# Two adaLN layers on eight cores: a new order of ScalarE and VectorE work in the scan, bf16 gate products, and a hidden product one expert earlier

## The chip, the cores and the metric

The kernel runs as one program on the 8 NeuronCores of one Trainium2 chip. Each core takes one batch element (4 of them) and computes both layers' mixers for all 1024 tokens; in the last layer each core of a pair finishes its own 512 tokens. The cores do not talk to each other. The metric is the device time of the slowest core, in microseconds. Engines: PE (TensorE, matrix products), DVE (VectorE), ACT (ScalarE), POOL (GpSimd), SP (SyncE, which only issues transfers here).

## What is computed

Two transformer-like layers, each with a mixer and a feed-forward part, both behind a layer norm with a learned modulation. The first mixer is a selective scan over 1024 steps with 32 heads (state 64 x 64), rotated B and C vectors, and a gated output; the second part of layer 0 is an attention of 8 heads whose values and outputs are chosen from 8 experts by a sigmoid gate. Layer 1 has a causal attention of 16 heads and then a small transformer block whose feed-forward part is a mixture of 8 experts, two per token.

```python
h = a_t * h + g_t * Bx + b_t * prevBx            # scan, per head; Bx = x_t outer B_t
y = einsum('bhpn,bhn->bhp', h, C_t)
...
gates = softmax(xf @ gW + gb)                    # last part: top 2 of 8 experts
h = relu(einsum('nd,edf->enf', xf, W1) + b1[:, None, :])
y = einsum('enf,efd->end', h, W2) + b2[:, None, :]
out = einsum('ne,end->nd', w, y)
```

## The kernel before

All tensors are held transposed (channels on the 128 partitions, tokens along the row) and nearly everything stays on chip. Each engine's program is a hand-written sequence; the only order between engines is semaphores, one step per named instruction (`Steps`, `.upto(name, round)`). Whoever stands behind a waiting instruction on the same engine waits too.

**Scan** (`scan_pe_chunks`, `scan_act`, `scan_dve_chunks`, `scan_pool`): 16 rounds, one pair of heads each, 8 chunks of 128 tokens per round. The next round's "front" (angles, rotated B and C, weighed x, decays) is woven into the present one. In a round PE transposes rotated B in two halves (T0, T1, L734), forms the angle sums of the next round (theta, L683 to L685), masked decay exponents for two chunks at a time (E0 to E3, L744 and L750, bank 4), the projection of the previous round (L820), chunk states (S0, S1, L773), B times C (G0 to G3, L761, bank 5), the output (Y0 to Y3, L789 to L798), the tokens of x (L709) and the decays (L717). ACT copies the transposes (`btok`, L950), takes the exponential of E (`pairs`, M0 to M3, L955), copies rotated C into blocks (`blocks`, C00 to C11, L964, four chunks at a time), and computes sine and cosine (`angles`, L917 to L920), SiLU of z (L975) and a square (L991). DVE multiplies G by M (`weigh`, Gm0 to Gm3, L1136), runs the chunk recurrence (`state`, H0 to H6, L1150, L1152), the rotations (`rotate_b`, `rotate_c`, L1113, L1115), `weigh_xw` and `weigh_xq` (L1097) and the gate (L1159). POOL finishes the rotations (L558 for B, L573 for the two halves of C), weighs x once more (L565), makes Cdec (L590) and sums squares (L599).

ACT's order in a round before, with POOL's C halves awaited in `blocks`:

```python
btok(0)
blocks(0)
btok(1)
pairs(0)
if ahead:
    angles()
```

**Gates of the expert attention** (`gate_step`, `turn_pe`, `turn_act`): DVE finds the best expert per head and token in eight steps (add, reciprocal, max, equality, priority, max2, hot, gm; L2014 to L2030). PE turns the one-hot gates (L1988, 64 rows) and the best gate values (L1991, 8 rows at partition 64) by f32 products with the identity into banks 6 and 7; ACT copies them to `hotT` (bf16) and `gT` (f32) (L2000). The order of the first items behind is written out in `OPENING`: `turn0 x100 x110 x141 x150 qk0 ...`; `x` items are score tiles whose maximum DVE takes (L1899), `qk` is a query/key product of three partial products (L683 to L685), split by ACT (L1699, L1700) and DVE (L1883, L1886).

**Expert outputs** (end of `att_pe` and `att_dve`): for 4 head pairs, one step for the best gate (e = -1: product L1634 of `gwide` and `gT`, 8 rows) and 8 steps for the experts (product L1636 of `wide` and `hotT`, bf16). DVE multiplies (L1957), PE projects the product of the step before (L1647).

**Last experts** (`moe_pe`, `moe_act`, `moe_dve`): `hidden(e)` is two products (L2315), ACT's ReLU follows (L2363); `weights(e)` spreads a token's weight by four transposes (L2322), DVE multiplies (L2423), `outputs(e)` accumulates two products (L2329). `hidden`'s h0 and h1 and the weights' step wB are in one semaphore `fh_pe`. PE's order: the gate logits, `hidden(0)`, a wait for DVE's choice of experts, the transposes T (L2341), `weights(0)`, b2 (L2346), then per expert `hidden(e + 1)`, `weights(e + 1)`, `outputs(e)`.

Of the kernel before, what the change touches and what calls it, by code (L numbers as in the profile page):

```python
# [23 lines left out]
T = 1024  # L24
P = 128
# [15 lines left out]
FF = 256  # L41
FH, FD = 16, 8
NEG = -1.0e30
EPS = 1e-5
# [63 lines left out]
def adaln_kernel(nc, A, out, parts_dram):  # L108
# [5 lines left out]
    with ctx:  # L114
# [148 lines left out]
        g_x, gates = (cv.take(NT * 8, NE) for _ in range(2))  # L263
        g_m, g_p = cv.take(NT * 8), cv.take(NT * 8)

        hotT = Carve(arena[0:NE * 8], cv.at + NT * 8 * NE)
        hotT.at = cv.at
        g_e = cv.take(NT * 8, NE)
        hotT = hotT.take(T, dtype=BF16, parts=NE * 8)

        at_wide = cv.at
        wide = cv.take(4, NE, P, dtype=BF16, parts=NE * 8)
        cv.at = at_wide
        gT, gwide = (cv.take(*n, parts=P)[NE * 8:NE * 8 + 8] for n in ((T,), (4, P)))
        cv.at = place + 4 * T + 2 * T + T + 8 * T
# [87 lines left out]
        so_pe = steps("so_pe", ["out"])  # L363
        sb_act = steps("sb_act", ["T0", "C00", "C01", "T1", "M0", "silu", "M1", "C10", "C11", "M2", "M3"])
        sq_act = steps("sq_act", ["sq"])
        sb_dve = steps("sb_dve", ["H0", "H1", "Gm0", "H2", "H3", "H4", "Gm1", "Gm2", "u0", "H5", "H6", "Gm3", "u1"])
        sb_pool = steps("sb_pool", ["Cdec"])
# [6 lines left out]
        gt_pe = steps("gt_pe", ["gates", "turned"])  # L374
        gt_act = steps("gt_act", ["exp", "hot", "best"])
        gt_pool = steps("gt_pool", ["ones", "best", "wide0", "wide1", "wide2", "wide3"])
        GATE_STEPS = ["add", "gate", "max", "eq", "prio", "max2", "hot", "gm"]
# [24 lines left out]
        fe_in = sem("fe_in")  # L402
        fh_pe = steps("fh_pe", ["h0", "h1", "wB"])
        fe_pe = steps("fe_pe", ["y"])
# [449 lines left out]
        def scan_act(act):  # L854
# [87 lines left out]
            def chunks(r, p, par, ahead, more=True):  # L942
# [23 lines left out]

                btok(0)
                blocks(0)
                btok(1)
                pairs(0)  # L970
                if ahead:
# [156 lines left out]
        def scan_dve_chunks(dve, r, p, par, ahead):  # L1128
# [42 lines left out]
            if ahead:  # L1171
                rotate_b()
            state(4)
            weigh(1)
            if ahead:
# [308 lines left out]
        def att_pe(pe, moe):  # L1484
# [137 lines left out]
            if moe:  # L1622
# [3 lines left out]
                for n in range(NOUT + 1):  # L1626
                    if n < NOUT:
                        r, e = OUT_STEPS[n]
                        if n >= 2:
                            pe.wait_ge(*mf_dve.upto(f"w{n - 2}"))  # L1630
                        for i, t in enumerate((slice(0, HALF), slice(HALF, T))):
                            o = bank(2 + 2 * (n % 2) + i)
                            if e < 0:
                                last = mm(o, gwide[:, r], gT[:, t], start=True, stop=True)  # L1634
                            else:
                                last = mm(o, wide[:, r, e], hotT[:, t], start=True, stop=True)  # L1636
                        last.then_inc(*mf_pe.step(f"g{n}"))
# [120 lines left out]
        def att_pool(pool, moe):  # L1758

            S = mo if moe else at  # L1760
            if moe:
                pool.wait_ge(*sf_dve.upto("x1"))
                pool.memset(KB[HD:KR].bitcast(F32), 1.0).then_inc(*gt_pool.step("ones"))
                pool.wait_ge(*gt_pool.upto("ones"))
                best = slice(NE * 8, NE * 8 + 8)
                pool.tensor_tensor(gwide.rearrange("r q (h k) -> r (q h) k", h=2),
                                   ident[best, best].unsqueeze(2).to_broadcast([8, 8, HD]),
                                   one_col[best].unsqueeze(2).to_broadcast([8, 8, HD]), ALU.mult
                                   ).then_inc(*gt_pool.step("best"))
                pool.wait_ge(*gt_pool.upto("best"))  # L1770
                for r in range(2):
                    rest_of_weights(pool, S, r)

            SELECTORS_AFTER = [step for step in FIRST[moe] if by_pool(*step)][:4]
# [204 lines left out]
        def turn_pe(pe):  # L1979

            pe.wait_ge(*gt_dve.upto("hot"))
            for at in (6, 7):
                _, name, r = TURNS[True]["turn", at, 0, None]
                if name:
                    pe.wait_ge(*mo.m_dve.upto(name, r))
            for c in range(NT):
                o = bank(6 + c // 4)[:, P * (c % 4):P * (c % 4) + P]
                mm(o[0:NE * 8], g_x[:, 8 * c:8 * c + 8].rearrange("t h e -> t (h e)"), ident, start=True, stop=True)  # L1988
            for c in range(NT):
                o = bank(6 + c // 4)[:, P * (c % 4):P * (c % 4) + P]  # L1990
# [17 lines left out]
        def gate_step(dve, at):  # L2008

            U = [P, NT * 8, NE]  # L2010
            name = GATE_STEPS[at]
            if name == "add":
                dve.wait_ge(*gt_act.upto("exp"))
                last = dve.tensor_scalar(g_e, g_e, 1.0, None, ALU.add)  # L2014
            else:
                dve.wait_ge(*gt_dve.upto(GATE_STEPS[at - 1]))
# [292 lines left out]
        def moe_pe(pe):  # L2309
# [7 lines left out]
            def weights(e, par):  # L2317
# [3 lines left out]
                for c in range(QT):  # L2321
                    last = pe.transpose(bank(4 + par)[:, P * c:P * c + P], we[par][:, c:c + 1].to_broadcast([P, P]), ident)  # L2322
                last.then_inc(*fh_pe.step("wB"))

# [41 lines left out]
        def moe_dve(dve):  # L2366
# [46 lines left out]
            def weights(e, par):  # L2413

                dve.wait_ge(*fh_pe.upto("wB", e - 2))
                dve.tensor_copy(we[par], wgt[:, :, e]).then_inc(*fw_dve.step("we"))

            def weigh(e, par):

                dve.wait_ge(*fh_pe.upto("wB", e))  # L2420
                for f in range(2):
# [296 lines left out]
```

## Time and profile before

| | |
|---|---|
| median of 3 runs | 1319.35 us (1313.5 to 1322.06) |
| the profiled execution | 1319.38 us, span 1317.8 us on the slowest core (core 5) |
| other cores, span | 1303.2 to 1317.6 us |
| busy share of the span | PE 87%, DVE 66%, ACT 51%, POOL 47% |

Core 5 by stretches (us from the span's start):

| stretch | what | PE busy | DVE busy | ACT busy | POOL busy | granted clock |
|---|---|---|---|---|---|---|
| 65 to 410 | scan, 16 rounds | 327.71 | 276.92 | 232.80 | 192.61 | 0.99 |
| 410 to 470 | norm, gates, opening | 40.32 | 39.17 | 23.01 | 29.31 | 0.81 |
| 470 to 656 | expert attention | 169.06 | 143.51 | 80.66 | 123.71 | 0.97 |
| 656 to 752 | expert outputs | 88.58 | 46.15 | 2.57 | 1.40 | 0.96 |
| 752 to 1058 | causal attention | 278.61 | 202.84 | 187.72 | 209.97 | 0.94 |
| 1058 to 1264 | last attention | 165.03 | 104.47 | 98.01 | 14.58 | 0.76 |
| 1264 to 1318 | last experts, norm | 42.19 | 16.77 | 14.43 | 0.00 | 0.85 |

In a timeline row the number behind the start is how long the group ran; in brackets stands the idle time of the engine before it and what the profile takes to have ended it.

### The profile page before, as it was taken

How to read it: one execution, taken by the hardware profiler on the slowest of the kernel's cores; microseconds unless marked ns; L12 is line 12 of the kernel's file. 1: busy time of each engine (PE TensorE's matmuls, PEld its weight loads, DVE VectorE, ACT ScalarE, POOL GpSimd, SP SyncE). 2: the span in 40 equal slices, each digit the busy share in tenths (PEclk: the TensorE clock that was granted, in tenths of full speed). 3: DMA queues.
4: the chain of work that ended last, by engine and by line, in shares of the span. 5: the costliest groups of instructions: out<-in, count | busy, mean ns of one | idle time of the engine just before them, and what ended most of it. 6: DMA issues, size and time to landing. Idle time of an engine off the chain costs nothing.

```text
span 1317.8 us, 21105 instructions; the slowest of 8 cores (1303.2 to 1317.8 us)
## 1 busy us (share of the span) xinstructions
PE 1150.4 (87%) x5844; PEld 647.2 (49%) x5844; DVE 869.9 (66%) x1320; ACT 674.9 (51%) x940; POOL 619.8 (47%) x646
## 2 busy tenths in 40 slices
PE   5699999999996778989999869999999987898777
PEld 2277777777773545545423246555555432121133
DVE  4768887888873877878644466776777626677122
ACT  4666767676755433453400146666666422466622
POOL 7755565656552657768300007888777640000000
PEclk8889999999999889999989969999999886688969
DMA  5000000000001000100000000000000020000000
GB/s 177 8 2 4 3 4 3 3 3 3 3 3 42 1 0 22 52 2 1 1 16 28 16 6 8 7 3 6 7 7 1 1 78 0 1 1 1 1 1 8
DMA packets 8750, 17.62 MB, mean 13 GB/s; under 512 B 3200, under 2 KB 5120, under 8 KB 8128
## 3 DMA queue, kind: packets, MB, share of 16 engines
q1 hardware_dynamic: 8640, 16.27, 4.1%
q8 instruction: 54, 0.88, 0.3%
q14 instruction: 56, 0.46, 0.1%
HBM read 15.81 MB, written 0.46 MB: 12 GB/s over the span
## 4 chain that ended last, share of the span: by engine, by line
PE 56%; DVE 15%; ACT 12%; issue 11%; POOL 4%; DVEq 0%; DMA 0%; ACTq 0%; POOLq 0%; SPq 0%
PE PS L1592 6%; PE PS L1647 5%; PE PS L1544 4%; PE PS L1564 4%; PE PS L1565 3%; PE PS L2141 3%; PE PS L2163 2%; PE PS L683 2%; DVE arena L1113 2%; PE PS L2127 2%; PE PS L1604 2%; ACT arena L964 2%; PE PS L685 2%; PE PS L684 2%; DVE arena L1899 2%
## 5 line engine op out<-in xcount | busy, mean ns | idle before, releaser
L1737 ACT ACTIVATE arena<-PS 128x1024 f32<-128x1024 f32 (+3 forms) x192 | 124.1, 649 | 195.7 <-PE PS L1565 119.1
L1832 POOL TENSOR_TENSOR arena<-arena 128x896 f32<-128x896 f32 (+6 forms) x154 | 198.3, 1293 | 11.9 <-ACT arena L1737 11.4
L1899 DVE TENSOR_REDUCE arena<-PS 128x1 f32<-128x512 f32 (+3 forms) x288 | 146.8, 550 | 57.3 <-PE PS L1547 40.0
L1592 PE MATMUL PS<-arena 128*64 128x512 f32 (+3 forms) x576 | 114.8, 505 | 3.4 <-POOL arena L1813 2.5
L1564 PE MATMUL PS<-QA,KA 128*128 128x512 f32 (+3 forms) x288 | 112.7, 397 | 3.1 <-DVE QB L1867 2.9
L1813 POOL TENSOR_SCALAR_AFFINE_SELECT arena<-arena 128x128 f32<-128x128 f32 x128 | 47.1, 370 | 132.4 <-ACT arena L1737 132.2
L1544 PE MATMUL PS<-KA,QA 128*128 128x512 f32 (+3 forms) x288 | 97.6, 401 | 10.3 <-ACT QA L1708 5.5
L2276 DVE TENSOR_REDUCE arena<-PS 128x1 f32<-128x512 f32 x128 | 82.5, 685 | 34.2 <-PE PS L2141 33.0
L1565 PE MATMUL PS<-QB,KB 72*128 72x512 f32 (+3 forms) x288 | 102.1, 356 | 0.0
L2090 POOL TENSOR_TENSOR arena<-arena 128x512 f32<-128x512 f32 x4 | 5.1, 1268 | 180.1 <-ACT arena L2212 180.1
L558 POOL TENSOR_TENSOR arena<-arena 128x1024 f32<-128x1024 f32 x16 | 37.8, 2363 | 98.9 <-DVE arena L1115 98.9
L2231 ACT ACTIVATE arena<-PS 128x1024 f32<-128x1024 f32 x64 | 64.4, 1024 | 31.0 <-PE PS L2152 30.5
L1544 PEld LDWEIGHTS PS<-KA,QA 128*128 128x128 f32 x288 | 54.8, 199 | 46.3 <-issue 42.8
L1564 PEld LDWEIGHTS PS<-QA,KA 128*128 128x128 f32 x288 | 57.1, 198 | 41.0 <-issue 37.5
L1957 DVE TENSOR_TENSOR arena<-arena,PS 128x1024 f32<-128x1024 f32 x36 | 43.6, 1220 | 44.9 <-PE PS L1636 36.9
L761 PE MATMUL PS<-arena 128*128 128x256 f32 x256 | 69.8, 396 | 1.4 <-ACT arena L964 1.0
L1647 PE MATMUL PS<-arena 128*128 128x512 f32 x128 | 64.9, 632 | 3.9 <-DVE arena L1957 3.9
L2141 PE MATMUL PS<-arena,scan_w 64*128 64x512 bf16 x128 | 51.8, 472 | 16.9 <-DVE arena L2276 16.8
L1113 DVE SCALAR_TENSOR_TENSOR arena<-arena,small 128x1024 f32<-128x1024 f32 x32 | 53.5, 1672 | 9.3 <-PE PS L750 8.3
L1150 DVE SCALAR_TENSOR_TENSOR arena<-arena,PS 64x64 f32<-64x64 f32 x192 | 53.5, 279 | 8.3 <-PE PS L773 1.4
L1565 PEld LDWEIGHTS PS<-QB,KB 72*128 72x128 f32 x288 | 56.5, 196 | 4.4
L573 POOL TENSOR_TENSOR arena<-arena 128x512 f32<-128x512 f32 x32 | 40.0, 1271 | 37.7 <-DVE arena L1115 37.7
(343 smaller groups left out, 2765.9 us busy)
## 6 DMA issues: line engine op xcount, KB each, us to landing
scan_w<-in_proj SPq DMA_DIRECT2D x3, 1024.0 KB, 13.4
arena<-in_moe_v SPq DMA_DIRECT2D x4, 512.0 KB, 4.4
arena<-in_moe_out SPq DMA_DIRECT2D x4, 512.0 KB, 5.4
scan_w<-in_ffn_experts SPq DMA_DIRECT2D x1, 2048.0 KB, 11.3
scan_w<-in_scan_out SPq DMA_DIRECT2D x1, 1024.0 KB, 18.1
arena<-in_att_qk SPq DMA_DIRECT2D x8, 128.0 KB, 2.1
arena<-in_mod SPq DMA_DIRECT2D x1, 768.0 KB, 8.1
xT<-in_x SPq DMA_DIRECT2D x1, 512.0 KB, 4.6
```

Of the source, the lines that this page charges most:

```text
L761: last = mm(bank(5)[:, 2 * P * k:2 * P * k + 2 * P], Bro[par][:, P * c:P * c + P], Cblk[:, c].rearrange("n h t -> n (h t)"), start=True, s ...
L1113: dve.scalar_tensor_tensor(dst, BCn[k], cols[:, k, bass.ts(p, 1)], cos_t, ALU.add, ALU.mult).then_inc(*sa_dve.step(name + "1"))
L1544: last = mm(B[:, 0:k1 - k0], QA[:, par, h, P * i:P * i + P], KA[:, par, h, k0:k1], start=True, stop=not diag, skip_group_check=True)
L1564: mm(o, KA[:, par, h, P * j:P * j + P], QA[:, par, h, q0:q1], start=True, stop=False, skip_group_check=True)
L1565: last = mm(o, KB[0:KR, par, h, P * j:P * j + P], QB[0:KR, par, h, q0:q1], start=False, stop=not (diag and moe), skip_group_check=True)
L1592: last = mm(bank(i)[64 * h:64 * h + 64, q0 - HALF * i:q1 - HALF * i], V1[:, par, j, h, :], Pq[:, j % 2, h, q0:q1], start=(j == 0), stop=(j ...
L1647: last = mm(bank(i), wo_e[:, r % 2, e, :], v2(masked[:, e % 2, :])[i], start=(n == 2), stop=(n == NOUT), skip_group_check=True)
L1737: act.activation(Pq[:, j % 2, h, P * j:T], bank(2 + 2 * h, 2)[:, P * j:T], ACT.Exp).then_inc(*S.s_act.step(f"e{u}"))
L1832: pool.tensor_tensor(acc[:, h, P * j:T], acc[:, h, P * j:T], Pq[:, j % 2, h, P * j:T], ALU.add).then_inc(*S.s_pool.step(f"a{u}", r))
L1899: dve.tensor_reduce(dst, B[:, 0:n], AX.X, ALU.max).then_inc(*S.m_dve.step(name, r))
L2141: mm(bank(6 + h), Qs[g][a][row, P * i:P * i + P], v2(Ks[g][a])[f][row], start=True, stop=True, tile_position=(64 * h, 0)).then_inc(*fm_pe. ...
L2276: dve.tensor_reduce(mhalf[:, 2 * a + h, f, i:i + 1], bank(6 + h), AX.X, ALU.max).then_inc(*fm_dve.step(f"x{a}{n}{h}"))
```

## The change

Three places of the kernel, in four edits.

1. Scan, ACT: the order becomes `btok(0)`, `pairs(0)`, `btok(1)`, `blocks(0)`; DVE: `weigh(1)` is issued before `state(4)`.
2. Gates: the one-hot gates are written as bf16 into `chosen`, 88 columns per chunk, of which 24 hold the best gate as a sum of three bf16 parts; POOL makes the parts in four steps. One bf16 product per chunk turns all 88 rows, and ACT copies them into one tile `hotT`. `gwide` becomes bf16 with 24 rows (two POOL steps instead of one), so L1634's product is bf16.
3. Last experts: `hidden(1)` is issued directly behind `hidden(0)`, later ones behind `outputs(e)`. The weights' step has its own semaphore.

```diff
                 btok(0)
+                pairs(0)
+                btok(1)
                 blocks(0)
-                btok(1)
-                pairs(0)
                 if ahead:
                     angles()
...
+            weigh(1)
             state(4)
-            weigh(1)
...
-                                last = mm(o, gwide[:, r], gT[:, t], start=True, stop=True)
+                                last = mm(o, gwide[:, r], hotT[NE * 8:ROWS, t], start=True, stop=True)
...
+                pool.wait_ge(*gt_dve.upto("max"))
+                pool.tensor_tensor(parts_of_best[0], by_chunk[0], one_col.unsqueeze(2).to_broadcast([P, NT, 8]), ALU.mult
+                                   ).then_inc(*gt_pool.step("part0"))
+                pool.wait_ge(*gt_pool.upto("part0"))
+                pool.tensor_tensor(by_chunk[1], by_chunk[0], parts_of_best[0], ALU.subtract).then_inc(*gt_pool.step("rest0"))
...
+            pe.wait_ge(*gt_pool.upto("part2"))
             for c in range(NT):
-                o = bank(6 + c // 4)[:, P * (c % 4):P * (c % 4) + P]
-                mm(o[0:NE * 8], g_x[:, 8 * c:8 * c + 8].rearrange("t h e -> t (h e)"), ident, start=True, stop=True)
-            for c in range(NT):
-                o = bank(6 + c // 4)[:, P * (c % 4):P * (c % 4) + P]
-                last = mm(o[NE * 8:NE * 8 + 8], g_m[:, 8 * c:8 * c + 8], ident, start=True, stop=True, skip_group_check=True,
-                          tile_position=(0, NE * 8))
+                last = mm(bank(6 + c // 4)[0:ROWS, P * (c % 4):P * (c % 4) + P], chosen[:, c], identb, start=True, stop=True)
...
-            for step, dst, rows in (("hot", hotT, slice(0, NE * 8)), ("best", gT, slice(NE * 8, NE * 8 + 8))):
-                for f in range(2):
-                    last = act.activation(v2(dst)[f], bank(6 + f)[rows], ACT.Copy)
-                last.then_inc(*gt_act.step(step))
+            for f in range(2):
+                last = act.activation(v2(hotT)[f], bank(6 + f)[0:ROWS], ACT.Copy)
+            last.then_inc(*gt_act.step("best"))
...
             elif name == "hot":
-                last = dve.tensor_tensor(g_x, g_x, g_p.unsqueeze(2).to_broadcast(U), ALU.is_equal)
+                last = dve.tensor_tensor(hot, by_chunk(g_x), by_chunk(g_p.unsqueeze(2).to_broadcast(U)), ALU.is_equal)
             elif name == "gm":
-                last = dve.tensor_tensor(gm, g_x, gates, ALU.mult)
+                last = dve.tensor_tensor(by_chunk(gm), hot, by_chunk(gates), ALU.mult)
...
             hidden(0, 0)
+            hidden(1, 1)
             pe.wait_ge(*fg_dve.upto("w"))
...
             for e in range(NE):
                 if e + 1 < NE:
-                    hidden(e + 1, (e + 1) % 2)
                     weights(e + 1, (e + 1) % 2)
                 outputs(e, e % 2)
+                if e + 2 < NE:
+                    hidden(e + 2, e % 2)
```

## Rows read from the trace of the kernel before

**Rows 1.** Waits, 65 to 410 us: instruction, who ended the wait, total us, times, longest.
```profile
PE PS L773 <- ACT arena L950: 12.2, 15, 1.0
```

**Rows 2.** Timeline of ACT in one scan round: start, us, engine, line, operation.
```profile
198.55 1.28 ACT L964 ACTIVATE arena<-arena 64x512 f32<-64x512 f32 x2 [1.97 <-POOL arena L573]
199.86 0.60 ACT L950 ACTIVATE arena<-PS 128x512 f32<-128x512 f32 x1
...
200.96 1.28 ACT L917 ACT_TABLE_LOAD   x1
...
204.36 1.15 ACT L920 ACTIVATE arena<-arena,half_pi 128x1024 f32<-128x1024 f32 x1
...
207.73 0.60 ACT L955 ACTIVATE arena<-PS 128x512 f32<-128x512 f32 x1
208.22 1.27 ACT L964 ACTIVATE arena<-arena 64x512 f32<-64x512 f32 x2
```

**Rows 3.** Timeline of PE in the same round.
```profile
197.35 0.39 PE L750 MATMUL PS<-arena 128*128 128x128 bf16 x4
197.57 0.61 PE L734 MATMUL PS<-ident,arena 128*128 128x128 f32 x4
...
207.24 2.05 PE L709 MATMUL PS<-scan_w,hT 128*128 128x128 f32 x16
```

**Rows 4.** Timeline of DVE in the same round.
```profile
205.68 1.28 DVE L1113 SCALAR_TENSOR_TENSOR arena<-arena,small 128x1024 f32<-128x1024 f32 x1 [0.65 <-PE PS L750]
...
208.19 0.57 DVE L1150 SCALAR_TENSOR_TENSOR arena<-arena,PS 64x64 f32<-64x64 f32 x2
208.80 0.69 DVE L1136 TENSOR_TENSOR arena<-PS,arena 128x512 f32<-128x512 f32 x1
209.53 2.35 DVE L1097 TENSOR_TENSOR arena<-PS,arena 128x1024 f32<-128x1024 f32 x2
```

**Rows 5.** One line of the kernel, L1918: ns min/median/max, first and last start.
```profile
L1918 DVE TENSOR_TENSOR arena<-arena x12: 1224/2601/2764, 542.6 to 1060.7; 128x1024 f32<-128x1024 f32 x12
```

**Rows 6.** Timeline around the gate turn, PE, ACT, DVE and POOL.
```profile
429.98 0.73 POOL L1670 TENSOR_TENSOR wqk_lo<-arena,wqk_hi 128x256 fp32r<-128x256 f32 x1 [6.00 <-ACT wv_hi L1664]
...
440.86 3.31 PE L1988 MATMUL PS<-ident,arena 128*64 128x128 f32 x16 [2.94 <-DVE arena L2028]
...
443.92 0.32 POOL L1795 TENSOR_TENSOR arena<-arena 128x64 f32<-128x64 f32 x1
...
444.50 0.68 DVE L1886 SCALAR_TENSOR_TENSOR QB<-PS,QA 64x512 fp32r<-64x512 f32 x1
...
446.11 2.17 ACT L2000 ACTIVATE arena<-PS 64x512 bf16<-64x512 f32 x4 [5.37 <-PE PS L1991]
```

**Rows 7.** Timeline of PE and DVE at a pair's boundary in the expert outputs.
```profile
677.75 0.60 PE L1636 MATMUL PS<-arena 64*128 64x512 bf16 x2
...
678.53 1.22 DVE L1957 TENSOR_TENSOR arena<-arena,PS 128x1024 f32<-128x1024 f32 x1 [1.23 <-PE PS L1636]
...
680.20 1.98 PE L1634 MATMUL PS<-arena 8*128 8x512 f32 x4
```

**Rows 8.** Timeline of PE and DVE in the last experts.
```profile
1272.49 0.60 PE L2341 MATMUL PS<-ident,arena 128*8 128x128 f32 x4 [2.63 <-DVE arena L2410]
...
1274.44 1.28 DVE L2423 TENSOR_TENSOR arena<-arena,PS 128x512 f32<-128x512 f32 x2 [1.66 <-ACT arena L2363]
...
1275.88 3.78 PE L2315 MATMUL PS<-arena,scan_w 128*128 128x512 f32 x4
1279.45 0.85 PE L2322 MATMUL PS<-ident,arena 128*128 128x128 f32 x4
1280.14 1.88 PE L2329 MATMUL PS<-arena,scan_w 128*128 128x512 f32 x4
```

**Rows 9.** Stretches of 1 us there: busy time of PE, PEld, DVE, ACT, POOL; granted clock; DMA.
```profile
1270.00:1271.00 1.00, 0.00 (x0) 0.00 (x0) 0.60 (x4) 0.00 (x0) 0.00 (x0) 1.00 0.04 8
...
1278.00:1279.00 1.00, 1.00 (x2) 0.32 (x2) 0.00 (x0) 0.69 (x1) 0.00 (x0) 0.50 0.00 0
```

More of the change, by code:

```diff
@@ L42 @@
 FH, FD = 16, 8
+ROWS = NE * 8 + 3 * 8
 NEG = -1.0e30
@@ L263, in adaln_kernel @@
         g_x, gates = (cv.take(NT * 8, NE) for _ in range(2))
-        g_m, g_p = cv.take(NT * 8), cv.take(NT * 8)
-        hotT = Carve(arena[0:NE * 8], cv.at + NT * 8 * NE)
+        g_m, g_p, g_r = cv.take(NT * 8), cv.take(NT * 8), cv.take(NT * 8)
+        hotT = Carve(arena[0:ROWS], cv.at + NT * 8 * NE)
         hotT.at = cv.at
         g_e = cv.take(NT * 8, NE)
-        hotT = hotT.take(T, dtype=BF16, parts=NE * 8)
+        hotT = hotT.take(T, dtype=BF16, parts=ROWS)
         at_wide = cv.at
@@ L273, in adaln_kernel @@
         cv.at = at_wide
-        gT, gwide = (cv.take(*n, parts=P)[NE * 8:NE * 8 + 8] for n in ((T,), (4, P)))
+        gwide = cv.take(4, P, dtype=BF16)[NE * 8:ROWS]
+        cv.at = at_wide + 2 * T
+        chosen = cv.take(NT, ROWS, dtype=BF16)
         cv.at = place + 4 * T + 2 * T + T + 8 * T
@@ L363, in adaln_kernel @@
         so_pe = steps("so_pe", ["out"])
-        sb_act = steps("sb_act", ["T0", "C00", "C01", "T1", "M0", "silu", "M1", "C10", "C11", "M2", "M3"])
+        sb_act = steps("sb_act", ["T0", "M0", "T1", "C00", "C01", "silu", "M1", "C10", "C11", "M2", "M3"])
         sq_act = steps("sq_act", ["sq"])
-        sb_dve = steps("sb_dve", ["H0", "H1", "Gm0", "H2", "H3", "H4", "Gm1", "Gm2", "u0", "H5", "H6", "Gm3", "u1"])
+        sb_dve = steps("sb_dve", ["H0", "H1", "Gm0", "H2", "H3", "Gm1", "H4", "Gm2", "u0", "H5", "H6", "Gm3", "u1"])
         sb_pool = steps("sb_pool", ["Cdec"])
@@ L374, in adaln_kernel @@
         gt_pe = steps("gt_pe", ["gates", "turned"])
-        gt_act = steps("gt_act", ["exp", "hot", "best"])
-        gt_pool = steps("gt_pool", ["ones", "best", "wide0", "wide1", "wide2", "wide3"])
+        gt_act = steps("gt_act", ["exp", "best"])
+        gt_pool = steps("gt_pool", ["ones", "best0", "best", "part0", "rest0", "part1", "part2", "wide0", "wide1", "wide2", "wide3"])
         GATE_STEPS = ["add", "gate", "max", "eq", "prio", "max2", "hot", "gm"]
@@ L402, in adaln_kernel @@
         fe_in = sem("fe_in")
-        fh_pe = steps("fh_pe", ["h0", "h1", "wB"])
+        fh_pe = steps("fh_pe", ["h0", "h1"])
+        wb_pe = steps("wb_pe", ["wB"])
         fe_pe = steps("fe_pe", ["y"])
@@ L1633, in att_pe @@
                             if e < 0:
-                                last = mm(o, gwide[:, r], gT[:, t], start=True, stop=True)
+                                last = mm(o, gwide[:, r], hotT[NE * 8:ROWS, t], start=True, stop=True)
                             else:
-                                last = mm(o, wide[:, r, e], hotT[:, t], start=True, stop=True)
+                                last = mm(o, wide[:, r, e], hotT[0:NE * 8, t], start=True, stop=True)
                         last.then_inc(*mf_pe.step(f"g{n}"))
@@ L1764, in att_pool @@
                 pool.wait_ge(*gt_pool.upto("ones"))
[L1765 to L1769, printed above, removed]
+                best = slice(NE * 8, ROWS)
+                dst = gwide.rearrange("r q (h k) -> r (q h) k", h=2)
+                part = [ident[best, NE * 8 + 8 * n:NE * 8 + 8 * n + 8].unsqueeze(2).to_broadcast([24, 8, HD]) for n in range(3)]
+                pool.tensor_tensor(dst, part[0], part[1], ALU.add).then_inc(*gt_pool.step("best0"))
+                pool.wait_ge(*gt_pool.upto("best0"))
+                pool.tensor_tensor(dst, dst, part[2], ALU.add).then_inc(*gt_pool.step("best"))
                 pool.wait_ge(*gt_pool.upto("best"))
@@ L1772, in att_pool @@
                     rest_of_weights(pool, S, r)
+                by_chunk = [g.rearrange("t (c h) -> t c h", h=8) for g in (g_m, g_r)]
+                parts_of_best = [chosen[:, :, NE * 8 + 8 * n:NE * 8 + 8 * n + 8] for n in range(3)]
+                pool.wait_ge(*gt_dve.upto("max"))
[3 more added lines that the diff above has]
+                pool.tensor_tensor(by_chunk[1], by_chunk[0], parts_of_best[0], ALU.subtract).then_inc(*gt_pool.step("rest0"))
+                pool.wait_ge(*gt_pool.upto("rest0"))
+                pool.tensor_tensor(parts_of_best[1], by_chunk[1], one_col.unsqueeze(2).to_broadcast([P, NT, 8]), ALU.mult
+                                   ).then_inc(*gt_pool.step("part1"))
+                pool.wait_ge(*gt_pool.upto("part1"))
+                pool.tensor_tensor(parts_of_best[2], by_chunk[1], parts_of_best[1], ALU.subtract).then_inc(*gt_pool.step("part2"))
             SELECTORS_AFTER = [step for step in FIRST[moe] if by_pool(*step)][:4]
@@ L2010, in gate_step, with by_chunk @@
             U = [P, NT * 8, NE]
+            hot = chosen[:, :, 0:NE * 8].rearrange("t c (h e) -> t c h e", e=NE)
             name = GATE_STEPS[at]
+            def by_chunk(a):
+                return a.rearrange("t (c h) e -> t c h e", h=8)
             if name == "add":
@@ L2322, in weights @@
                     last = pe.transpose(bank(4 + par)[:, P * c:P * c + P], we[par][:, c:c + 1].to_broadcast([P, P]), ident)
-                last.then_inc(*fh_pe.step("wB"))
+                last.then_inc(*wb_pe.step("wB"))
             def outputs(e, par):
@@ L2413, in weights @@
             def weights(e, par):
-                dve.wait_ge(*fh_pe.upto("wB", e - 2))
+                dve.wait_ge(*wb_pe.upto("wB", e - 2))
                 dve.tensor_copy(we[par], wgt[:, :, e]).then_inc(*fw_dve.step("we"))
             def weigh(e, par):
-                dve.wait_ge(*fh_pe.upto("wB", e))
+                dve.wait_ge(*wb_pe.upto("wB", e))
                 for f in range(2):
```

## The prediction

> **What bounds the kernel now.** I began with the clocks and spans of the cores (one program, eight phases of the TensorE clock, so the slowest core carries some luck), then the page's slices and its chain by line, and then the timeline of one example of each place that the diff touches. The chain is mostly PE, but what ends each place last differs, and the change has to be priced by place.
>
> *The scan*, 16 rounds of one head pair. PE looks almost full, yet once in a round it stands still: the first state product (L773) waits for ACT's copy of the second half of the B tokens (L950), 12.2 us in 15 rounds, 0.81 us each [rows 1]. ACT does that copy late because it stands behind `blocks(0)` (L964), which idled 1.97 us for POOL's C [rows 2]. Behind the copy come `pairs(0)`, a table load, three angle functions, SiLU, a second table load, `pairs(1)`. DVE waits twice: for the state product, and 0.65 us ahead of `rotate_b` (L1113) for the cosine [rows 4]; the trace names PE L750 there, but the row ahead of it that ends last is ACT's cosine, 204.36 + 1.15 = 205.51, and 205.68 is 0.17 behind it [rows 2, 4]. So the cycle that sets the round is POOL's C, ACT from `blocks(0)` to the cosine, DVE from `rotate_b` to the next `rotate_c`, POOL again.
>
> *The gates*. PE turns the one-hot gates and best gates in 32 f32 passes, 440.86 to about 446.0; ACT's four copies follow from 446.11 to 448.28 [rows 6]. *The output experts* are paced by PE; the gate product of a pair (L1634) is four f32 passes [rows 7]. *The last experts*: PE idles 2.63 us for the gate choice, then does the hidden product of expert 1 between that choice and the first output [rows 8].
>
> **The change part by part**
>
> **ACT's order in the scan.** `pairs(0)` needs E0, whose last product ends at 197.35 + 0.39 = 197.74; `btok(1)` needs the second transposes, 197.57 + 0.61 = 198.18 [rows 3]. Both now run while ACT would have stood waiting for POOL. An eviction holds ACT 0.49 us (207.73 to 208.22) [rows 2]: `pairs(0)` 197.83 (0.09 behind E0, my reading of a semaphore) to 198.32, `btok(1)` to 198.83 with 0.02 between instructions. `blocks(0)` starts there, 0.28 later than 198.55, lasts 1.28 and ends at 200.11. The table load follows at 200.13 instead of 200.96: the rest of ACT's chain, cosine included, is 0.8 earlier. What is late next? G0 needs `blocks(0)` at 200.11 but stands behind S0 on PE anyway; S0 needs `btok(1)` at 198.8 and is bound by PE's projection instead, so the 0.81 of PE's wait goes too and DVE's states come as much earlier as the cosine. DVE's cover for a later state is thus unchanged.
>
> **DVE's order, `weigh(1)` ahead of `state(4)`.** `weigh(1)` needs M1, which ends at 207.73 + 0.60 = 208.33, 2.82 behind the cosine's end; with the same 0.17 it can start 2.99 behind it. `rotate_b` leaves DVE free 208.19 - 205.51 = 2.68 behind the cosine. Before, `state(4)` (0.61, 208.19 to 208.80) covered that; now DVE stands 0.31 us. Queued behind are `state(4)`, then `weigh_xw`/`weigh_xq`, for which PE's decays and POOL's `xe` wait, so it is on the cycle. Of the 0.31, 0.12 is not new: `weigh(1)` would have let DVE go at 208.80 + 0.61 = 209.41 and `weigh_xw` began at 209.53, behind PE's token product (207.24 + 2.05) [rows 3, 4]. I price it at 0.2 lost. What it could bring, an earlier G2, is held by `blocks(1)` on ACT (208.22 + 1.27 = 209.49) [rows 2]. Bounds: 0 if M1 comes relatively earlier, 0.31 if the token product no longer waits.
>
> Scan: 15 rounds x (0.8 - 0.2) = **-9.0 us**. Bounds: at most PE's whole wait, 15 x 0.81 = -12.2; at least 0.3 a round, -4.5, if `pairs(0)` and `btok(1)` fall 0.3 later than read off.
>
> **Gate turn.** 32 passes become 8 bf16 passes and four ACT copies two. The next PE item needs DVE's last split (444.50 + 0.68 = 445.18), so of the turn, 440.86 to 446.0, at most 0.8 us is saved. Against it: PE, with less to do, idles from about 443 to 445.2. After a wait of 2.94 us the old turn began at the low level: 16 passes in 3.31, 0.21 each, where the scan's 16 passes of the same width took 2.05, 0.13 each [rows 3, 6]. The query/key product behind would then run at 1.2 GHz, and what follows comes between nothing and 1.5 us late; I take 0.7. And POOL now splits the best gates in four steps of 64 elements, 0.32 each by its add of that width [rows 6], beside DVE's choice. For the turn they are covered: it waits for `hot` until 440.86, and they start three DVE steps ahead. But they can hold up DVE: a DVE product of two SBUF tiles took 1.22 alone and a median of 2.60 beside POOL's sums [rows 5], which is the whole overlap; so of 4 x 0.32 = 1.28 us between nothing and all is lost. The nearest row says all: 1.3. The two POOL products for the wide selector, ahead of the weights, fall into the 6.00 us in which POOL waited for ACT [rows 6]. Sum: -0.8 + 0.7 + 1.3 = **+1.2**, bounds -0.8 and +2.0.
>
> The Trainium skill, "SBUF — State Buffer", section "Who interferes with whom", says that DVE and GpSimd share a pair of ports, held for a whole instruction, when the DVE instruction reads two SBUF tiles, and that a reduction never contends. The first half agrees with the L1918 row; no row here shows a reduction beside POOL's small steps. By that rule only the priority and one-hot products could be caught, by one POOL step each: an estimate of 0.6 instead of 1.3, and a total 0.7 lower.
>
> **Gate products of the output.** Four times a f32 product of four passes, 1.98 us, becomes a bf16 one like L1636's, 0.60: 1.38 less [rows 7]. The first lies before DVE's normalisation, while PE waits; it brings nothing. The other three stand in PE's uninterrupted stream, where DVE is idle 1.23 us ahead of a product of 1.22 [rows 7]: 3 x 1.38 = **-4.1**. Bounds -3.5 and -4.3.
>
> **Last experts.** Hidden 1 goes into PE's 2.63 us of idle time, 1269.86 to 1272.49. At the high level such a group of four passes takes 1.88 (L2329 at 1280.14), at the low level 1275.88 to 1279.45 = 3.57; the granted clock was 1.00 at 1270 [rows 8, 9]. So the transposes come 0 to 0.9 later than 1272.49. The b2 product behind them ends where hidden 1 began, 1275.88; the weights take 1280.14 - 1279.45 = 0.69, and the first output starts at about 1276.6 instead of 1280.14. DVE's product for it is ready at 1274.44 + 1.28 [rows 8]. From there the same groups follow in another order, PE without a gap. That is -3.6; but the clock was still 0.50 at 1278 [rows 9], and a first output at the low level gives 3.57 - 1.88 = 1.7 back. I take **-3.0**, bounds -1.0 and -4.2.
>
> **Sum.** -9.0 + 1.2 - 4.1 - 3.0 = -14.9. The profiled execution took 1319.38 (span 1317.8 and 1.6 around it), as good as the median of 1319.35; 1319.4 - 14.9 = **1304.5 us**. Best bounds together: -12.2 - 0.8 - 4.3 - 4.2 = -21.5, 1298; worst: -4.5 + 2.0 - 3.5 - 1.0 = -7.0, 1312.
>
> **The rivals**
>
> *The scan's saving is eaten by DVE's new wait.* If `weigh(1)` finds M1 later than the 0.31 (ACT's second table load and `pairs(1)` are on the same chain), a round loses what ACT wins. For it: the wait sits directly on the cycle. Against: both ends hang on the same cosine, so the distance is fixed. With nothing left in the scan: 1319.4 + 1.2 - 4.1 - 3.0 = 1313.5 us. Chance 0.22.
>
> *The output products bring nothing.* If DVE or a weight transfer paces the pair's boundary, -4.1 goes: 1308.6. For it: DVE's two products at a boundary depend on each other. Against: DVE's idle 1.23. Chance 0.07.
>
> *Slower: `blocks(0)` now waits for PE.* In the old order it needed only POOL. Now it stands behind `pairs(0)` and `btok(1)`, and so behind theta and E0 on PE, and behind the two transfers that E0 needs. Break-even in a round is where the transposes end 0.6 us later than 198.18; each 0.1 beyond costs 1.5 us in the scan, and from 1.0 late the 5.9 us of the other parts are used up too. At 1.5 late: 15 x 0.9 = 13.5, 1319.4 + 13.5 - 5.9 = 1327. For it: PE has no slack elsewhere. Against: E0 and the transposes followed each other without a gap in the row. Chance 0.06.
>
> **How the numbers follow.** My forecast has 0.65: 1304.5, its own range 1298 to 1311. Two runs in ten may fall outside 1297 to 1313, which takes in the second rival, the first one's price, and the 8.6 us by which the three runs of before differ. About 1%, 13.2 us, is what a measurement of this kernel can tell from no change; the border is 1306. Of the forecast's 0.65 about 0.55 lies below it, and 0.03 of the second rival, since the scan can reach its upper bound: faster 0.58. Same 0.36: the rest of the forecast, the first rival and most of the second. Slower 0.06: the third.
>
> **What would show it.** In the scan: no wait of L773 on L950; `blocks(0)` of ACT behind L955 and L950 with the idle time before it gone; the cosine 0.8 nearer to POOL's C; a DVE wait of about 0.3 us ahead of L1136 for ACT L955. In the gates: a turn of 8 passes, POOL's four steps beside DVE's choice, the clock at 0.50 when the query/key product starts. In the output: three boundaries 1.4 us shorter. At the end: one hidden group more ahead of the transposes, and the first output 2 to 4 us nearer to them. The forecast falls if ACT's wait moves to PE's transposes, if DVE's wait is near 0.8, or if the granted clock of the attention stages, in which nothing is changed, falls on the slowest core.

## The result, and the profile after

The changed kernel took 1307.65 us (median of 6 runs) beside 1320.64 us of the kernel before (median of 6). Two of the changed kernel's six executions were slower at a lower clock; they count in its median, but are left out of every ratio. The ratio is 0.9881, 95% interval 0.9832 to 0.993. Against the profiled 1319.4 us this gives 1303.7 us, 15.7 less (9.2 to 22.2), 0.8 below the forecast of 1304.5 and inside its range. The change makes the kernel faster; whether by more than the 1% at which I set my border (1306 us), the interval leaves open.

The profiled execution took 1312.25 us. The view of the cores (span, mean granted clock) shows that its slowest core is not a typical one:

```profile
core 1: 1288.4 us, clock 0.935
core 2: 1308.0 us, clock 0.910
core 3: 1310.7 us, clock 0.909
...
core 5: 1290.2 us, clock 0.932
```

Two stretches of core 3 (stretch, length, busy time of PE, PEld, DVE, ACT and POOL, granted clock, DMA) show where its clock went:

```profile
75.00:185.00 110.00, 110.00 (x681) 86.41 (x680) 81.30 (x135) 70.50 (x100) 55.54 (x37) 0.81 0.01 3
190.00:365.00 175.00, 172.08 (x1228) 133.02 (x1226) 150.44 (x237) 126.46 (x178) 101.31 (x66) 1.00 0.01 3
```

From 75 to 185 us the cores 2 and 3 ran at 0.81 of full speed, and a scan round there took 23.67 us (121.57 to 145.23, from one first table load of `angles` to the next); at 1.00 it took 20.66. Before, the slowest cores (4 and 5) had such a stretch in the last attention instead. So the stages are compared on the cores that had no such stretch in them. T stands for the transposes behind the choice of the last experts, x020 for the first score tile behind the first query/key products:

| place | before | after | change | forecast |
|---|---|---|---|---|
| scan, 2nd to 16th table load of `angles` (14 rounds) | 298.8 | 290.1 | -8.7 | -9.0 (15 rounds; 14 make -8.4) |
| one-hot step to the score tile x020 | 12.32 | 12.51 | +0.2 | +1.2 |
| expert outputs, first gate product to last projection | 94.0 | 89.8 | -4.2 | -4.1 |
| last experts, transposes T to the first output | 7.8 | 3.4 | -4.4 | -3.0 |
| sum | | | -17.1 | -14.9 |

The 12.32 of before is that of six cores; the other two had 11.11 and 12.07. And x020 is not where the gate edit stops costing. From the one-hot step on to the first gate product of the expert outputs it took 217.1 us without the gate edit and 218.9 with it. These are means of 40 cores each, over five profiles without it (the kernel before, each order alone, one copy moved, the last experts alone) and five with it (the changed kernel twice, the gates alone, the old VectorE order twice); single cores spread by 1.4 and 1.0. Of the 1.8, 0.4 lies ahead of x020 and 1.4 in the unchanged expert attention behind it. With 1.8 in place of 0.2 the sum is -15.5.

In the page of the changed kernel, the busy shares and the chain by engine:

```profile
PE 1149.4 (88%) x5812; PEld 659.5 (50%) x5812; DVE 868.1 (66%) x1320; ACT 671.5 (51%) x938; POOL 622.5 (47%) x651
...
PE 70%; DVE 12%; issue 7%; ACT 6%; POOL 3%; DMA 1%; DVEq 0%; ACTq 0%; SPq 0%; POOLq 0%
```

The busy sums hardly moved. The chain did: the page of before had PE 56%, DVE 15%, ACT 12%, issue 11%. The same holds core by core: PE had 55 to 62% of it before and has 66 to 71% now, ACT 9 to 12% and now 6 to 7%. The chain leads through other engines less often.

**Scan.** Lines of the unchanged functions stand 4 further down now (L954 is the copy that was L950). Core 0, waits from 80 to 365 us (instruction, who ended the wait, total, times, longest), then ACT's timeline of one round, then DVE's:

```profile
ACT arena L959 <- PE PS L754: 18.1, 14, 1.3
DVE arena L1117 <- ACT arena L924: 12.1, 13, 1.2
DVE arena L1140 <- ACT arena L959: 3.9, 14, 0.3
```

```profile
175.94 0.60 ACT L959 ACTIVATE arena<-PS 128x512 f32<-128x512 f32 x1 [1.31 <-PE PS L754]
176.44 0.59 ACT L954 ACTIVATE arena<-PS 128x512 f32<-128x512 f32 x1
176.91 1.27 ACT L968 ACTIVATE arena<-arena 64x512 f32<-64x512 f32 x2
178.20 1.28 ACT L921 ACT_TABLE_LOAD   x1
...
181.60 1.15 ACT L924 ACTIVATE arena<-arena,half_pi 128x1024 f32<-128x1024 f32 x1
...
184.97 0.60 ACT L959 ACTIVATE arena<-PS 128x512 f32<-128x512 f32 x1
```

```profile
182.92 1.28 DVE L1117 SCALAR_TENSOR_TENSOR arena<-arena,small 128x1024 f32<-128x1024 f32 x1 [0.88 <-ACT arena L924]
...
185.67 0.69 DVE L1140 TENSOR_TENSOR arena<-PS,arena 128x512 f32<-128x512 f32 x1 [0.27 <-ACT arena L959]
186.28 0.56 DVE L1154 SCALAR_TENSOR_TENSOR arena<-arena,PS 64x64 f32<-64x64 f32 x2
186.87 2.35 DVE L1101 TENSOR_TENSOR arena<-PS,arena 128x1024 f32<-128x1024 f32 x2
```

The wait of the state product for ACT's copy [rows 1] is gone. ACT no longer idles ahead of `blocks(0)` [rows 2]; its wait of 1.31 us now stands ahead of `pairs(0)` and ends with E0 of PE. DVE still waits for the cosine and has the new wait of 0.27 us for M1 ahead of `weigh(1)` [rows 4].

The cycle can be split at the cosine. From the end of POOL's first half of C (L573, now L577) to the end of the cosine a round of core 0 took 7.16 us before and takes 6.34 now (medians from 150 to 400 us): 0.82 nearer, as forecast. From there to the next such C it took 14.21 and takes 14.31; in that part lies DVE's new wait.

**Gate turn**, core 0, timeline of POOL, DVE and PE:

```profile
430.04 0.69 DVE L2040 TENSOR_TENSOR arena<-arena 128x512 f32<-128x512 f32 x1
430.08 0.80 POOL L1781 TENSOR_TENSOR arena<-arena,one_col 128x64 bf16<-128x64 f32 x1 [1.47 <-DVE arena L2038]
430.83 0.69 DVE L2042 TENSOR_TENSOR arena<-arena,prio 128x512 f32<-128x512 f32 x1
431.03 0.66 POOL L1784 TENSOR_TENSOR arena<-arena 128x64 f32<-128x64 f32 x1
431.63 0.69 DVE L2044 TENSOR_REDUCE arena<-arena 128x64 f32<-128x512 f32 x1
431.83 0.29 POOL L1786 TENSOR_TENSOR arena<-arena,one_col 128x64 bf16<-128x64 f32 x1
...
432.27 0.30 POOL L1789 TENSOR_TENSOR arena<-arena 128x64 bf16<-128x64 f32 x1
432.42 0.70 DVE L2046 TENSOR_TENSOR arena<-arena 128x512 bf16<-128x512 f32 x1
...
433.38 0.61 PE L2005 MATMUL PS<-identb,arena 128*88 128x128 bf16 x8 [2.26 <-DVE arena L2046]
...
437.85 0.45 PE L1548 MATMUL PS<-KA,QA 128*128 128x128 f32 x1 [3.86 <-DVE QB L1903]
```

DVE's steps take 0.69 or 0.70 us, 0.69 before; it is POOL's first two that are stretched. From the maximum (L2038) to the one-hot step (L2046) DVE took 3.17 us before and takes 3.17 now, on every core. The turn is 0.61 us of PE; the score tile behind it begins 437.85 - 432.42 = 5.43 us behind the one-hot step (L2046), on all eight cores, where it was 6.17 on most before.

**Output and last experts.** PE at a pair's boundary on core 3, then at the last experts on core 0 (L2333 is `hidden`, L2360 T, L2365 b2, L2347 the first output):

```profile
690.00 1.98 PE L1651 MATMUL PS<-arena 128*128 128x512 f32 x4
691.91 0.60 PE L1638 MATMUL PS<-arena 24*128 24x512 bf16 x2
692.45 1.98 PE L1651 MATMUL PS<-arena 128*128 128x512 f32 x4
```

```profile
1241.96 6.37 PE L2333 MATMUL PS<-arena,scan_w 128*128 128x512 f32 x8
1248.31 0.60 PE L2360 MATMUL PS<-ident,arena 128*8 128x128 f32 x4
1249.73 1.09 PE L2365 MATMUL PS<-arena,small 8*128 8x512 f32 x2 [0.36 <-ACT arena L2378]
1251.69 1.96 PE L2347 MATMUL PS<-arena,scan_w 128*128 128x512 f32 x4 [0.28 <-DVE arena L2443]
```

The gate product takes 0.60 where it took 1.98 [rows 7]. The hidden product of expert 1 fills PE's idle time [rows 8], and b2 behind it takes 1.09 us; it took 2.04 before.

### The profile page after: what moved, and what is told of

The parts are those of the page before. It is cut to its first block, busy times and chain, and to the rows that moved or that the text cites. A ratio compares the mean times of both kernels' runs of the same rounds, so it can differ in the third digit from the quotient of the medians.

```text
span 1310.7 us, 21050 instructions; the slowest of 8 cores (1288.4 to 1310.7 us)
## 1 busy us (share of the span) xinstructions
PE 1149.4 (88%) x5812; PEld 659.5 (50%) x5812; DVE 868.1 (66%) x1320; ACT 671.5 (51%) x938; POOL 622.5 (47%) x651
## 4 chain that ended last, share of the span: by engine, by line
PE 70%; DVE 12%; issue 7%; ACT 6%; POOL 3%; DMA 1%; DVEq 0%; ACTq 0%; SPq 0%; POOLq 0%
PE PS L1596 6%; PE PS L1651 5%; PE PS L1548 4%; PE PS L1568 4%; PE PS L765 4%; PE PS L1569 3%; PE PS L687 3%; PE PS L689 3%; PE PS L688 3%; PE PS L2159 2%; PE PS L824 2%; PE PS L802 2%; PE PS L2181 2%; PE PS L1608 2%; DVE arena L1101 2%
## 5 line engine op out<-in xcount | busy, mean ns | idle before, releaser
L2108 POOL TENSOR_TENSOR arena<-arena 128x512 f32<-128x512 f32 x4 | 5.1, 1270 | 171.5 <-ACT arena L2230 171.5
L765 PE MATMUL PS<-arena 128*128 128x256 f32 x256 | 73.1, 411 | 2.8 <-DVE arena L1154 0.9
L959 ACT ACTIVATE arena<-PS 128x512 f32<-128x512 f32 x64 | 38.0, 594 | 63.9 <-PE PS L754 31.0
L2159 PE MATMUL PS<-arena,scan_w 64*128 64x512 bf16 x128 | 47.3, 428 | 17.7 <-DVE arena L2294 17.6
L1900 DVE TENSOR_TENSOR KA<-PS,KA 64x512 fp32r<-64x512 f32 x48 | 33.3, 694 | 37.9 <-ACT KA L1703 36.9
## 6 DMA issues: line engine op xcount, KB each, us to landing
scan_w<-in_scan_out SPq DMA_DIRECT2D x1, 1024.0 KB, 19.2
```

The source lines that it names most:

```text
L765: last = mm(bank(5)[:, 2 * P * k:2 * P * k + 2 * P], Bro[par][:, P * c:P * c + P], Cblk[:, c].rearrange("n h t -> n (h t)"), start=True, s ...
L2159: mm(bank(6 + h), Qs[g][a][row, P * i:P * i + P], v2(Ks[g][a])[f][row], start=True, stop=True, tile_position=(64 * h, 0)).then_inc(*fm_pe. ...
```

## Experiments

### ScalarE's order alone

```diff
                 btok(0)
+                pairs(0)
+                btok(1)
                 blocks(0)
-                btok(1)
-                pairs(0)
```

> The kernel before with ScalarE's new order alone (pairs(0), btok(1), blocks(0)); VectorE keeps state(4) ahead of weigh(1). My theory (ScalarE's chain to the cosine sets the round, and the VectorE order costs 0.2): pitch of the rounds 0.8 to 0.9 us shorter than before, some 0.1 to 0.2 more than the 0.71 that the two orders gave together, first to last sine about -12.8 us on undisturbed cores, whole run about -12 us (ratio 0.990). Rival (the VectorE order is part of the gain): pitch less than 0.7 shorter here. Nothing moves in gates, outputs and last experts.

Ratio 0.9932 (0.9883 to 0.9982). The pitch (median distance of one round's table load from the next) is 20.54 us beside 21.38: -0.84, and the 14 rounds sum to 288.5, -10.3. So the order of DVE is no part of the gain.

### VectorE's order alone

```diff
+            weigh(1)
             state(4)
-            weigh(1)
```

> The kernel before with VectorE's new order alone (weigh(1) ahead of state(4)), ScalarE as before. My theory: VectorE stands about 0.3 us ahead of weigh(1) for the exponential M1, and a round gets 0.2 us longer, +3 us over the scan. Rival (the order brings something by itself: an earlier G times M product lets PE go on earlier): a round gets shorter by 0.1 or more, -1.5 us or more. Third: it changes nothing (within 0.05 a round), because PE's decays and tokens set what follows anyway.

Ratio 1.0019 (0.9984 to 1.0055); pitch 21.47, +0.09. The wait is the forecast one; DVE's timeline, core 0:

```profile
208.69 0.69 DVE L1136 TENSOR_TENSOR arena<-PS,arena 128x512 f32<-128x512 f32 x1 [0.28 <-ACT arena L955]
```

Of 0.28 us a round pays a third.

### The gate edit alone

Its edit is part 2 of the change, with nothing of the parts 1 and 3.

> The kernel before with the bf16 gate products alone. Forecast: three pair boundaries in the expert outputs 1.38 us shorter each, stage -4.1 us; from the one-hot step to the last opening item (x020) +0.2 to +0.5 us, because the query/key product behind the turn runs at the low clock; together -3.6 us, ratio 0.997, hardly to be told in the whole time, to be read by stages. Rival (GpSimd's four part steps hold VectorE up): +1.2 in the opening, VectorE's steps of the choice longer than the 0.69 us of before.

The stages did what was expected: expert outputs 89.8 us (-4.2), x020 at 12.51 on all cores. But the whole did not get shorter: ratio 1.0039 (0.9995 to 1.0084), and the 0.997 that I expected lies outside. 1.8 us are lost again between the one-hot step and the first gate product (218.6 us in this profile). And on seven of the eight profiled cores the unchanged causal attention, from the last output projection to its last product, took 309 to 320 us; a core without a fall of the clock takes 302 to 304. The kernel before has both kinds too (302.7 to 316), and with the turn done five times over (below), which has this edit too, seven cores of eight stayed at 303 to 304. The means of eight cores are 303.7 to 312.0 in the seven profiles with the edit (307.7 together) and 305.5 to 307.4 in the five without (306.4). Whether the edit makes such falls more frequent is not settled.

### The last experts alone

```diff
             hidden(0, 0)
+            hidden(1, 1)
             pe.wait_ge(*fg_dve.upto("w"))
```

With the later `hidden` behind `outputs(e)` and the separate semaphore, as in the change.

> The kernel before with the earlier hidden products of the last experts alone. Forecast was -3.0 us; the changed kernel showed -4.4 from the weight transposes to the first output. If that is this part's own, the same -4.4 here, with the granted clock at 1.00 from the transposes on, ratio 0.9967. Rival (the high clock came from something earlier in the changed kernel): clock 0.50 behind the transposes, b2's product near 2.0 us, -2.5 to -3.

Ratio 0.9954 (0.9905 to 1.0003). From T to the first output 3.3 to 3.4 us on all cores, -4.4 again, so it is this part's own. Two stretches of 1 us on core 0, the second with T's start at 1262.74:

```profile
1258.00:1259.00 1.00, 1.00 (x2) 0.34 (x1) 0.58 (x5) 0.00 (x0) 0.00 (x0) 0.50 0.00 0
1262.00:1263.00 1.00, 0.37 (x4) 0.24 (x4) 0.62 (x5) 0.00 (x0) 0.00 (x0) 1.00 0.00 0
```

PE works through the two hidden groups, the clock rises during them and is up when T starts, on all eight cores. Before, PE idled 2.63 us there and b2 ran at the low level.

### One copy moved, the exponential not

```diff
                 btok(0)
-                blocks(0)
                 btok(1)
+                blocks(0)
                 pairs(0)
```

> The kernel before with one step of ScalarE moved: btok(1) ahead of blocks(0), pairs(0) still behind it. That takes away PE's 0.81 us wait of the first state product for that copy, but only 0.51 us of ScalarE's chain to the cosine. My theory (ScalarE's chain sets the round): pitch 0.5 us shorter, -7.5 us over the scan. Rival (PE's wait sets it): 0.8 shorter, -12 us. Rival (the exponential M0 is what counts): nothing.

Pitch 21.07, -0.31; ratio 0.998 (0.9931 to 1.0028). The waits of core 4 have no line of L773 for L950 any more, so PE's whole 0.81 us were taken away, and the round gained 0.31: PE's wait did not set it. ACT's timeline, core 4, tells why 0.31 and not the 0.5 that I expected:

```profile
195.88 0.60 ACT L950 ACTIVATE arena<-PS 128x512 f32<-128x512 f32 x1 [1.70 <-PE PS L734]
196.38 1.27 ACT L964 ACTIVATE arena<-arena 64x512 f32<-64x512 f32 x2
197.67 0.60 ACT L955 ACTIVATE arena<-PS 128x512 f32<-128x512 f32 x1
198.28 1.28 ACT L917 ACT_TABLE_LOAD   x1
```

The copy now waits for PE's transposes and holds `blocks(0)` back; in the prediction this was the 0.28 by which `blocks(0)` starts later. Split at the cosine, 0.16 of the 0.31 lie ahead of it (7.00 us) and 0.14 behind it (14.07). ACT's order alone has 6.47 and 14.08: the same 0.13 behind the cosine, which PE's lost wait may be worth (that is not shown apart), and all of the step from here to the whole order ahead of it. That step moves `pairs(0)` into ACT's wait too and brings 21.07 - 20.54 = 0.53, one eviction of ACT (0.50: 195.88 to 196.38).

### The changed kernel again, and with the old VectorE order

> The changed kernel unedited, beside the others on one chip. Per core the parts alone gave, by stages: scan -11.9 us (ScalarE's order), 0 to -1 (VectorE's order), output products -3.5, opening +0.3, last experts -4.4. If they add up, about -19 us on cores whose clock is undisturbed and a ratio of 0.986 to 0.990; if the gate edit makes the clock fall more often in the attention behind it (its core spans alone did not get shorter), several cores show 6 us or more extra between the last output projection and the last attention, ratio above 0.990.

On a second chip the ratio was 0.9919 (0.9875 to 0.9964). Pitch 20.66, x020 12.52, outputs 89.7, T to the first output 3.4: the stages repeat within 0.1 us. The median core of these runs was 1295.6 us, beside 1308.9 of the kernel before on the same chip: 13.3 less, where the stages give 17.1, or 15.5 with the whole way to the first gate product. In the one profiled run the unchanged causal attention took 310.2 us in the mean of the eight cores, beside 307.4 in the profile of before: 2.8 us that can account for the rest. The two profiles come from different chips, so this is a reading and no proof.

```diff
-            weigh(1)
             state(4)
+            weigh(1)
```

> The changed kernel with VectorE's old order (state(4), then weigh(1)). My forecast: VectorE's 0.3 us wait for M1 goes and a round is 0.2 shorter than in the changed kernel, -3 us. Rival, after the two orders alone: the wait lies beside other work, within 0.05 a round, under 1 us in all. Third: the order helps beside ScalarE's, and a round gets longer without it.

Pitch 20.54 to 20.63 where the changed kernel has 20.66, and 288.5 for the 14 rounds instead of 290.1: the new DVE order costs up to 0.12 us a round, 1.6 in all. Ratio to the kernel before 0.9844 (0.9747 to 0.994), too wide to show this in the whole.

### The turn five times over

```diff
-            for c in range(NT):
+            for c in [c for _ in range(5) for c in range(NT)]:
```

> The changed kernel with the turn's 8 products done five times over (40 passes, about 3 us), so that PE does not stand idle between the turn and the first query/key products; the results are the same. My theory (the shorter turn costs the high clock for the opening): the granted clock is 1.00 at the query/key products behind the turn, and from the one-hot step to x020 it takes 0.7 to 1.0 us less than the 12.5 of the changed kernel. Rival (DVE's and ScalarE's chain sets x020, not PE's clock): within 0.2 of 12.5. Where the first score tile comes behind the longer turn, up to 0.3 us later.

The clock stayed up, or came back in time, on some cores only, and so one run holds both cases: x020 came 11.10 to 11.12 us behind the one-hot step on the three cores whose clock was 1.00 at the query/key products, 12.52 on the three where it was 0.50 there, 12.03 and 12.12 on two that lost it midway. The low clock costs this opening 1.4 us. The first score tile stood at 5.43 in all cases, so the longer turn delayed nothing. Ratio 0.9849 (0.9772 to 0.9926).

### Old VectorE order, and PE busy ahead of the turn too

```diff
-            pe.wait_ge(*gt_dve.upto("hot"))
...
+            for n in range(20):
+                mm(bank(6 + n % 2)[0:ROWS, 0:P], identb[:, 0:ROWS], identb, start=True, stop=True)
+            pe.wait_ge(*gt_dve.upto("hot"))
             pe.wait_ge(*gt_pool.upto("part2"))
-            for c in range(NT):
+            for c in [c for _ in range(6) for c in range(NT)]:
```

> The changed kernel with VectorE's old order, and with PE kept busy around the turn: 20 short products ahead of the wait for the one-hot step and the turn done six times over; the results are the same. VectorE's old order: rounds of 20.54 us, -1.8 us over the scan against the changed kernel. Filler: where the turn done five times left the clock at 1.00, x020 came 11.1 us behind the one-hot step, and 12.5 where it fell. If the idle time of PE ahead of and behind the turn is what lets the clock fall, 11.1 on most cores, -1.4. Together -3 us against the changed kernel, core spans at an undisturbed clock near 1288, ratio to the kernel before 0.984 to 0.989. Rival: the clock falls by something else, and x020 stays at 12.5 on as many cores.

> The changed kernel with VectorE's old order again, beside the filled one on one chip: rounds of 20.54 us, x020 12.5 us behind the one-hot step on all cores, about 1.4 us slower than the filled one, core spans at an undisturbed clock near 1289.5.

The filled kernel also has the old VectorE order; the unfilled one is the changed kernel with that order alone. Filled, x020 came at 11.1 to 11.2 us on all eight cores, beside 12.51 on all eight without the filler. The same two-microsecond stretches behind the one-hot step of core 0, first the changed kernel, then the filled one:

```profile
436.42:438.42 2.00, 0.57 (x3) 0.60 (x3) 1.74 (x3) 0.00 (x0) 1.81 (x2) 0.50 0.01 4
438.42:440.42 2.00, 2.00 (x9) 1.62 (x9) 1.49 (x4) 0.00 (x0) 1.71 (x4) 0.50 0.00 0
```

```profile
433.24:435.24 2.00, 0.57 (x5) 0.56 (x6) 1.83 (x4) 0.98 (x2) 1.81 (x2) 1.00 0.01 4
435.24:437.24 2.00, 2.00 (x12) 1.70 (x12) 1.37 (x5) 0.67 (x2) 1.71 (x4) 1.00 0.00 0
```

Ratios to the kernel before, both on one chip: filled 0.9855 (0.9793 to 0.9917), unfilled 0.9834 (0.977 to 0.9897). The median core was 1284.1 us filled and 1285.8 unfilled, 1.7 apart, but by the slowest core the two can't be told apart. By stages, the filled kernel is 3.0 us better than the changed one (1.6 in the scan, 1.4 in the opening); the whole times, from different chips, are too wide to confirm it. On to the first gate product the filler is worth more: 216.4 us filled, 219.6 unfilled (means of eight cores, one profile each). So the gate edit's loss there is lost clock. Against the kernel before on this chip (1305.0) the unfilled median core is 19.2 us faster, where the stages give 15.5 and 1.6: more than the stages here, less on the second chip.

## Why the prediction was right or wrong

**The scan: right in mechanism and nearly in size.** ACT's order brought 0.84 a round (forecast 0.8), and the copy moved by itself showed that it is in the main the chain of ACT to the cosine, not PE's wait (0.13 or 0.14 of it at most). DVE's wait ahead of `weigh(1)` came as forecast, 0.27 long; it cost 0.12 where I had 0.2. In 14 rounds that is -10.3 and +1.6. The cosine came 0.82 nearer to POOL's C, the forecast sign. The first rival, in which that wait eats ACT's saving, is out: it eats a sixth. The slower one is out as well, though half of its mechanism is there: ACT does wait for PE's E0 now (1.31 us), but ends that wait early enough.

**The gates: the term for POOL was wrong.** The step that failed is "The nearest row says all: 1.3". POOL's four steps cost DVE next to nothing: from the start of the choice's first step to the one-hot step DVE took 8.3 us before and after on most cores (7.78 to 8.35 on all). In nine of the twelve L1918 rows [rows 5] a POOL sum had begun 0.45 to 0.71 us ahead of the DVE product and ran 1.2 to 1.7 us into it; the product took 1.1 to 1.5 longer. Here DVE's products began 0.04 and 0.20 us ahead of POOL's steps, and POOL waited, 0.80 and 0.66 us instead of 0.29. The one POOL step that began first (L1789, 0.15 ahead of L2046) ended 0.15 into the product, which took 0.70 instead of 0.69. The Trainium skill, "SBUF — State Buffer", section "Who interferes with whom", says that issue order decides who blocks, and that a reduction never contends. The trace agrees in both: POOL is held beside L2040 and L2042, products of two SBUF tiles that began first, and takes 0.29 beside the reduction L2044. Read with that half, the rule gives neither my 1.3 nor the 0.6 that I had from it, but a question of order.

Of the other two terms the turn held: it saved 0.74 (forecast 0.8). The clock was undersized. Up to x020 it took back 0.9 (forecast 0.7; 1.4 against a clock that stays up), but read on to the first gate product the stage is 1.8 longer, so that the clock cost about 2.4 there (in the mean of all cores the first score tile came 0.6 earlier). The stage's +1.8 beside the forecast +1.2 is luck: POOL's 1.3 was too much and the clock's 0.7 too little.

**Output: right.** -4.2 for -4.1, and the boundary as expected; the rival in which it brings nothing is out on all cores.

**Last experts: mis-sized.** The step that failed is "a first output at the low level gives 3.57 - 1.88 = 1.7 back. I take **-3.0**". The low level was read off the old trace, where it followed PE's idle time; the change removes that idle time and with it the low level. T did not start later (8.06 us behind the first gate logit, 8.08 before), the first output ran at the high level (1.96), b2 took 1.09 instead of 2.04, and -4.4 came out, 0.2 past the bound.

**The sum.** At the places of the table the terms missed by 2.2 us in all: 1.0 in the opening and 1.4 in the last experts, where more came out than I had, 0.1 in the output, and 0.3 the other way in the scan, which I had counted with a round more. The ratio's 15.7 us lie close to the forecast 14.9, but its interval (9.2 to 22.2) holds the table's 17.1 as well, so the agreement of the total proves no term. In part it is two misses that offset each other: the last experts gave 1.4 more, and the opening, followed to the first gate product, cost 0.6 more than I had. What was lost there is clock in code that did not change, which the forecast named as what would make it fall, without a price.

## What to carry to other kernels

When a wait of one engine names another engine's late copy, look at what else stands behind that copy: here moving that copy took away PE's whole wait of 0.81 us and gave 0.31, and the exponential queued with it on ACT gave the other 0.53. Work that fills an idle stretch of PE is worth more than its own time where the clock falls behind such a stretch, and shortening work ahead of a wait can cost the clock; so each shortened stage is to be read with the granted clock of the stage behind, and well past the first item. Price two engines on shared ports by which of them starts first: here the later one paid, and only for what was left of the other's step.

## What the runs showed of the hardware

A third level of the clock beside 1.00 and 0.50: 0.81, for some 85 to 120 us, on two neighbouring cores at a time in most profiled runs (cores 2 and 3 above, with cores 0 and 1 of the same die at 0.99 and 1.00; once, with the one copy moved, all four of a die), early in the scan or in the last attention, in kernels with and without the change. So the clock column of the kernel before is no mean of two levels alone: its core 5 was at 0.81 from 1140 to 1225 us, within the last attention's 0.76. A scan round then takes 23.67 instead of 20.66 us. The Trainium skill, "TensorE: Matmul & The Clock Gate", "Part 1: The HAM clock gate", names a current limit that takes a whole die to 13/16. The level agrees; the extent agrees in that one run, while in the others two cores of the die kept their full clock.

In the unchanged causal attention, single cores lose some 6 us at a time: a stretch of 302 to 304 us becomes about 309, 315 or 320. One such place, core 6 of the changed kernel, timeline of PE and then two stretches:

```profile
838.27 0.37 PE L1510 MATMUL PS<-ident,arena 128*8 128x128 f32 x1 [3.05 <-DVE arena L1881]
```

```profile
836.00:842.00 6.00, 3.73 (x14) 2.12 (x14) 4.90 (x6) 0.27 (x1) 2.10 (x4) 0.64 0.00 0
842.00:846.00 4.00, 4.00 (x16) 2.16 (x16) 2.63 (x4) 1.92 (x4) 2.13 (x5) 0.50 0.03 7
```

PE stood 3.05 us for DVE (0.16 at the same place on core 0, where the clock stayed 1.00), and some 10 us at the low level began in that wait. Why only some cores meet that wait was not tried and stays open; the slowest of eight cores collects it.
